# Two trains of zero products on TensorE in a two-layer adaLN kernel on eight cores

## The chip, the cores and the metric

One Trainium2 chip, all 8 of its cores, four on each die. Every core runs the same program on its own share of the work and none of them waits for another. The metric is the device time of one execution, in microseconds (us), which is that of its slowest core. TensorE is called PE here, VectorE DVE, ScalarE ACT, GpSimd POOL, SyncE SP.

## What is computed

Two transformer layers run one after the other over an input of 2 sequences with 1024 tokens of width 128. Both have the form below; 16 heads of width 8 each.

```python
h = _layernorm(x) * (1 + ca) + sa
x = x + ga * attention(h)
h = _layernorm(x) * (1 + cb) + sb
x = x + gb * feed_forward(h)
```

- First layer: causal attention with rotary positions; then a block that mixes the heads of one token with each other (`bthd,btgd->bthg`), and 8 experts, each a 128 by 128 matrix, which are all computed and weighted with a softmax gate.
- Second layer: full attention over 1024 tokens. Its scores are a product of queries and keys plus a product of 3-wide projections, `q_stp` with `cross(k3, v3)`. Then four rounds in which each token takes the best two of four experts (128 to 512 to 128).

## The kernel before

A sequence is shared by four cores. Each of them computes the whole first layer for its sequence, in 8 token tiles of 128, because the second attention needs keys and values of all tokens; of the second layer it computes 256 queries. The tiles form two halves of four, named by `g` (0 or 1), and four pairs.

The order of PE's work in the attentions and in what lies between them is made by a planner, `schedule()`, from costs, when the kernel is built. PE then runs through the list `plans[0]`. Every entry that writes PSUM takes one of the eight banks in a ring; `bank_of(x)` waits until the product that last lay in the bank has been read. The end of that list is, in this order: the experts of the last pair of tiles, `turn_x` of half 1, and then the products of half 1 for the second layer.

- `turn_x(g, b)` turns the normalised tokens of half `g` (four 128x128 transposes, line 824, through `turned`) into bank `b`. For half 1 it waits for `ln_xhat1` to reach 4, that is for DVE to write the last two tiles of `XH` (line 1426). For half 1 the bank is 7, which held an expert product before.
- `second_product` makes the products that follow: `a` and `b` (line 880), the queries (line 872), the keys (lines 877 and 879), `s` (line 875), the values (line 868). ACT copies the turned tokens to `hT` first (line 1185). ACT, DVE and POOL split keys, queries and `s` into three bf16 parts (lines 1206, 1213, 1467, 1813), and DMAs (line 690) put these into the layout `QT`, `KT` of the attention.
- After the list PE waits for the last readings of these products: `rest_ready1` at 5 (DVE) and `v_copied1` at 2 (ACT's copy of the values, line 1191). Then `attention(1)` begins with row maxima: `row_maxima` (line 916) writes one 128x512 product for each maximum that DVE takes (line 1507), and its first one waits for keys and queries to be in their layout.
- `idle_products(b, n, lo=0)` (line 812) makes `n` products of `STILL`, a tile of zeros, into bank `b`: 128 by 128 bf16 stationary, 512 columns, line 815. They signal nothing, and what they write isn't read. The kernel before has two such trains, both in the first layer: 22 of them ahead of its attention, 12 ahead of the second unit's row maxima.

Of the kernel before, what the change touches and what calls it, by code (L numbers as in the profile page):

```python
# [403 lines left out]
def build(nc, io, out):  # L404
    ctx = ExitStack()
    with ctx:
# [198 lines left out]
        for l in range(2):  # L605
            held = {}
            for k, x in enumerate(small[l]):
                ring = TURN if l or k < in_attention else ALL
                b = ring[(k if ring is TURN else k - in_attention) % len(ring)]
# [199 lines left out]
        def _(pe):  # L809
            mm, tr = nc.tensor.matmul, nc.tensor.transpose  # L810

            def idle_products(b, n, lo=0):

                for _ in range(n):
                    mm(PS[:, b, lo:512], STILL[:, 0:P], STILL[:, lo:512], start=True, stop=True)
# [6 lines left out]
            def turned(src, g, b):  # L822
                for t in range(GT * g, GT * g + GT):
                    last = tr(PS[:, b, P * (t % GT):P * (t % GT) + P], src[:, t, :], IDF)
                return last
# [30 lines left out]
                        transpose_group(1)  # L856

            def turn_x(g, b):
                pe.wait_ge(s["ln_xhat1"], 2 * g + 2)
                return turned(XH, g, b)  # L860

# [206 lines left out]
            def expert(which, b):  # L1068

                t, hf = which  # L1070
                if t == 0:
# [4 lines left out]
            forward = {"share": share, "attended": attended, "turn_h": turn_h, "turn_o": turn_o, "turn_n": turn_n, "latent": latent,  # L1076
                       "qkv": qkv, "sum_scores": sum_scores, "sum_values": sum_values, "out_product": out_product, "gate": gate,
                       "expert": expert, "turn_x": turn_x, "product": second_product}


# [16 lines left out]
            pe.wait_ge(s["scalar_read"], TOTAL[1])  # L1097
            pe.wait_ge(s["rest_ready1"], 5)
            pe.wait_ge(s["v_copied1"], 2)
            attention(1)  # L1100

            pe.wait_ge(s["dc_ready1"], 1)
# [919 lines left out]
```

## Time and profile before

| what | value |
|---|---|
| median of 3 runs | 458.41 us (457.68 to 459.11) |
| the profiled execution | 461.27 us |
| span of its slowest core, core 1 | 459.5 us |
| spans of the eight cores | 453.6 to 459.5 us |
| PE busy | 382.5 us, 83% of the span |
| DVE busy | 313.4 us, 68% |
| ACT busy | 212.7 us, 46% |
| PE's share of the chain that ended last | 52% |
| DVE's share of that chain | 22% |

Busy time says how long an engine had something in it. The chain of work that ended last goes back from the last instruction, at each step to what released it, so a piece of time that stands in it moves the end. The granted clock is the share of full speed that PE was given in a stretch: 1.00 is 2.4 GHz and 0.50 is 1.2 GHz, and no third level occurs in this profile; a value between them is a stretch in which the level changed. All rows are of core 1, the slowest, where the heading of a group names no other.

### The profile page before, as it was taken

The numbers are of one execution on the slowest core, as the hardware profiler recorded it, in microseconds if no ns is written. First come the engines' busy times: TensorE is split into PE (matmuls) and PEld (weight loads), VectorE is DVE, ScalarE is ACT, GpSimd is POOL, SyncE is SP. The second block draws the span as 40 slices with busy tenths as digits, with TensorE's granted clock in tenths as the row PEclk, the third lists the DMA queues.
The fourth block names the chain that finished last, engine by engine and source line by source line (L and its number), as shares of the span: only waits on it lengthen the run. The fifth ranks groups of instructions, "written<-read, shape, count | busy, mean of one in ns | idle before, by whom it ended". The sixth has DMA issues, their size and how long they took to land.

```text
span 459.5 us, 7138 instructions; the slowest of 8 cores (453.6 to 459.5 us)
## 1 busy us (share of the span) xinstructions
PE 382.5 (83%) x2472; PEld 207.3 (45%) x2472; DVE 313.4 (68%) x836; ACT 212.7 (46%) x410; POOL 100.9 (22%) x185
## 2 busy tenths in 40 slices
PE   1889959999998999998877898358887846888986
PEld 1432232232232357447455883111232215888985
DVE  3776727889898885783779548439887015766766
ACT  1330415557757754631313012130586854785874
POOL 4264186010111120320440053021221310000000
PEclk9997577999999999997779889575699776998989
DMA  7877000000000000005000110042002000000000
GB/s 194 202 176 188 2 1 9 10 10 6 2 9 1 9 1 1 9 6 61 0 0 1 34 36 5 1 109 102 1 5 97 5 4 1 1 1 1 2 0 13
DMA packets 12816, 15.13 MB, mean 33 GB/s; under 512 B 2507, under 2 KB 11691, under 8 KB 12268
## 3 DMA queue, kind: packets, MB, share of 16 engines
q1 hardware_dynamic: 12300, 14.26, 12.6%
q10 hardware_dynamic: 480, 0.42, 0.3%
q8 instruction: 20, 0.33, 0.3%
q14 instruction: 16, 0.13, 0.1%
HBM read 6.61 MB, written 0.13 MB: 15 GB/s over the span
## 4 chain that ended last, share of the span: by engine, by line
PE 52%; DVE 22%; issue 10%; ACT 7%; POOL 5%; DMA 2%; SPq 2%; POOLq 0%; ACTq 0%; DVEq 0%
PE PS L989 8%; PE PS L1052 7%; PE PS L916 6%; DVE NMA L1507 5%; PE PS L1045 4%; PE PS L958 3%; PE PS L963 3%; DVE X L1646 3%; SPq L690 2%; DVE NMB L1507 2%; PE PS L1120 2%; PE PS L1155 2%; ACT HMF L1368 2%; PE PS L1116 2%; ACT HMH L1371 2%
## 5 line engine op out<-in xcount | busy, mean ns | idle before, releaser
L1229 ACT ACTIVATE PB<-PS 128x1024 f32<-128x1024 f32 (+3 forms) x128 | 107.0, 866 | 57.3 <-PE PS L963 33.1
L916 PE MATMUL PS<-KT,QT 64*128 64x512 bf16 (+3 forms) x256 | 76.9, 386 | 11.9 <-DMA QT<-QP 4.8
L1504 DVE CUSTOM_DVE_ANT_0 CSV<-PS,CAUSAL 128x128 f32<-128x128 f32 (+3 forms) x128 | 56.1, 487 | 24.2 <-PE PS L916 23.3
L1507 DVE TENSOR_REDUCE NMA<-PS 128x1 f32<-128x512 f32 x96 | 60.0, 683 | 13.2 <-PE PS L916 13.2
L989 PE MATMUL PS<-PB,VA 128*32 128x256 f32 (+3 forms) x640 | 64.5, 478 | 2.0 <-ACT OT L1257 1.2
L916 PEld LDWEIGHTS PS<-KT,QT 64*128 64x128 bf16 x256 | 19.6, 95 | 76.1 <-DVE NMA L1507 21.4
L1368 ACT ACTIVATE HMF<-PS,COLS 128x256 f32<-128x256 f32 x64 | 32.1, 502 | 26.8 <-PE PS L1120 26.6
L958 PE MATMUL PS<-QT,KT 64*128 64x512 bf16 (+3 forms) x192 | 39.5, 345 | 0.2
L1733 DVE TENSOR_TENSOR HML<-HMF,HMH 128x256 fp32r<-128x256 f32 x64 | 26.1, 423 | 17.0 <-ACT HMH L1371 16.9
L1052 PE MATMUL PS<-PROD,PK 128*128 128x128 f32 x256 | 32.0, 289 | 2.3 <-DVE PROD L1596 2.2
L1052 PEld LDWEIGHTS PS<-PROD,PK 128*128 128x128 f32 x256 | 31.2, 204 | 5.5 <-issue 5.5
L1371 ACT ACTIVATE HMH<-PS,COLS 128x256 fp32r<-128x256 f32 x64 | 32.5, 507 | 0.0
L1116 PE MATMUL PS<-CTH,W1H 128*128 128x256 f32 x64 | 20.9, 326 | 4.9 <-DVE CTH L1748 3.6
L1239 ACT ACTIVATE NMT<-PS 48x128 bf16<-48x128 bf16 (+1 forms) x12 | 3.2, 268 | 42.0 <-PE PS L923 41.7
L1507 DVE TENSOR_REDUCE NMB<-PS 128x1 f32<-128x512 f32 x32 | 20.0, 683 | 3.1 <-PE PS L916 3.1
L989 PEld LDWEIGHTS PS<-PB,VA 128*32 128x32 f32 x640 | 13.0, 110 | 20.2 <-issue 10.6
L1120 PE MATMUL PS<-CTL,W1H 128*128 128x256 f32 x64 | 20.0, 312 | 1.1 <-DVE CTL L1753 1.1
L1646 DVE SCALAR_TENSOR_TENSOR X<-PS,GW,X 128x128 f32<-128x128 f32 x64 | 17.6, 344 | 3.6 <-PE PS L1074 3.4
L1117 PE MATMUL PS<-CTH,W1L 128*128 128x256 f32 x64 | 19.7, 308 | 0.0
L1596 DVE TENSOR_TENSOR PROD<-SCR,QF 128x2048 f32<-128x2048 f32 x8 | 18.3, 2284 | 1.8 <-ACT SCR L1310 1.7
L963 PE MATMUL PS<-LATER,IDB 128*128 128x128 bf16 x128 | 19.2, 235 | 0.0
L1116 PE MATMUL PS<-HMH,W2H 128*128 128x256 f32 x64 | 18.8, 294 | 0.0
(247 smaller groups left out, 670.9 us busy)
## 6 DMA issues: line engine op xcount, KB each, us to landing
KT<-KP SPq DMA_DIRECT2D x21, 128.0 KB, 3.9
CSV<-w SPq DMA_DIRECT2D x2, 1024.0 KB, 6.2
QT<-QP SPq DMA_DIRECT2D x12, 128.0 KB, 5.1
PK<-small SPq DMA_DIRECT2D x1, 1125.5 KB, 15.6
CSV<-rope SPq DMA_DIRECT2D x1, 1024.0 KB, 12.3
KT<-FILL SPq DMA_DIRECT2D x4, 256.0 KB, 12.8
PK<-first SPq DMA_DIRECT2D x1, 640.0 KB, 7.3
X<-x SPq DMA_DIRECT2D x2, 256.0 KB, 7.3
```

Source lines behind the costliest of these rows:

```text
L916: mm(PS[:, b, 0:wide], queries, KT[r:r + 64, c, 2 * q + r2, 0:wide], start=True, stop=True).then_inc(s[f"mx_full{l}"], 1)
L958: last = mm(PS[:, at + a, q0:HALF], KT[r:r + 64, j // GT, 2 * q + r2, P * (j % GT):P * (j % GT) + P], QT[r:r + 64, h, 2 * q + r2, q0:HALF] ...
L963: last = mm(PS[:, at + a, q0:q0 + P], IDB[:, :], LATER[:, :], start=False, stop=True)
L989: last = mm(PS[out_rows:out_rows + 32, 6, q0:w], VA[:, v0:v0 + 32], moving, start=first, stop=g == len(gs) - 1)
L1052: last = mm(PS[:, b, 0:P], IDF, PROD[:, 2 + i, P * g:P * g + P], start=g == 0, stop=g == H - 1)
L1116: mm(o, wh, xh, start=start, stop=False)
L1229: A(PB[:, n % 6, :, q0:512], PS[:, at:at + 2, q0:512], ACT.Exp, scale=scale).then_inc(s[f"exp_done{l}"], 1)
L1368: A(HMF[:, f, :], PS[:, 2 + f, 0:OWN], ACT.Gelu_apprx_tanh, bias=B1[:, e, f:f + 1])
L1371: A(HMH[:, k % (2 * FC), :], PS[:, 2 + f, 0:OWN], ACT.Gelu_apprx_tanh, bias=B1[:, e, f:f + 1]).then_inc(s["g_gelu"], 1)
L1504: V.tensor_tensor_reduce(spill, PS[:, b, 0:wide], CAUSAL[:, 512 - wide:512], 1.0, LOWEST, ALU.add, ALU.max, dst)\
L1507: V.tensor_reduce(dst, PS[:, b, 0:wide], AX.X, ALU.max).then_inc(s[f"vector_read{l}"], 1)
L1646: mix = V.scalar_tensor_tensor(X[:, u, :], PS[:, bank[0][task], P * e:P * e + P], GW[:, u, 4 * hf + e:4 * hf + e + 1], X[:, u, :], ALU.mul ...
```

## The change

Two calls are added, and nothing is taken away or moved.

```diff
             def turn_x(g, b):
+                if g == 1:
+                    idle_products(b, 20)
                 pe.wait_ge(s["ln_xhat1"], 2 * g + 2)
                 return turned(XH, g, b)
...
             pe.wait_ge(s["scalar_read"], TOTAL[1])
             pe.wait_ge(s["rest_ready1"], 5)
             pe.wait_ge(s["v_copied1"], 2)
+            idle_products(6, 12)
             attention(1)
```

The first train stands behind the wait for bank 7 and ahead of the wait for the last normalised tokens. The second stands behind the waits for the readings of the second layer's products and ahead of the wait for keys and queries, which is inside `attention(1)`.

## Rows read from the trace of the kernel before

**Rows 1.** Spans and mean granted clock of the cores, the slowest one.
```profile
core 1: 459.5 us, clock 0.877
```

**Rows 2.** Chain that ended last, 293 to 309 us: start, duration (us), what.
```profile
293.57 1.10 PE PS L824 x4
...
295.62 3.61 PE PS L880 x4
...
301.41 0.69 ACT KP L1206
...
308.27 0.63 PE PS L916 x2
```

**Rows 3.** PE in order of time: start, duration, instructions, [idle before <-releaser].
```profile
282.68 3.68 PE L1074 MATMUL PS<-WEG,hT 128*128 128x512 f32 x8
293.57 1.09 PE L824 MATMUL PS<-PK,XH 128*128 128x128 f32 x4 [7.22 <-DVE XH L1426]
...
302.27 1.16 PE L868 MATMUL PS<-PK,hT 128*128 128x128 f32 x8
308.27 1.01 PE L916 MATMUL PS<-KT,QT 64*128 64x512 bf16 x3 [4.84 <-DMA QT<-QP]
```

**Rows 4.** Stretches: length, PE busy (records), granted clock, DMA share, GB/s.
```profile
288.00:289.00 1.00, 0.00 (x0) 0.85 0.00 0
...
298.00:299.00 1.00, 1.00 (x2) 0.53 0.00 0
...
305.00:306.00 1.00, 0.00 (x0) 0.89 0.84 234
```

**Rows 5.** The two trains that the kernel has, PE in order of time.
```profile
25.68 4.91 PE L815 MATMUL PS<-STILL 128*128 128x512 bf16 x22
...
37.51 5.30 PE L815 MATMUL PS<-STILL 128*128 128x512 bf16 x12
```

**Rows 6.** Stretches behind those trains: busy times of PE, PEld, DVE, ACT, POOL; clock.
```profile
36.00:37.00 1.00, 0.90 (x3) 0.20 (x2) 1.00 (x5) 0.00 (x0) 0.28 (x2) 0.56 1.01 231
...
42.00:43.00 1.00, 1.00 (x5) 0.13 (x3) 0.00 (x0) 0.00 (x0) 0.00 (x0) 0.52 0.72 220
```

**Rows 7.** The same products for half 0, at full clock, PE in order of time.
```profile
241.51 0.60 PE L824 MATMUL PS<-PK,XH 128*128 128x128 f32 x4
243.07 1.96 PE L880 MATMUL PS<-hT,W 128*128 128x512 f32 x4 [0.96 <-ACT hT L1185]
```

**Rows 8.** ACT in order of time: its copy of the values.
```profile
304.39 0.57 ACT L1191 ACTIVATE VA<-PS 128x512 f32<-128x512 f32 x1
```

**Rows 9.** DVE in order of time: expert sums, row maxima, ends of three units.
```profile
279.68 4.10 DVE L1646 SCALAR_TENSOR_TENSOR X<-PS,GW,X 128x128 f32<-128x128 f32 x15 [0.51 <-PE PS L1074]
...
286.01 4.36 DVE L1646 SCALAR_TENSOR_TENSOR X<-PS,GW,X 128x128 f32<-128x128 f32 x16
...
308.89 4.88 DVE L1507 TENSOR_REDUCE NMA<-PS 128x1 f32<-128x512 f32 x8 [5.07 <-PE PS L916]
...
318.58 0.17 DVE L1511 TENSOR_TENSOR NM<-NMA,NMB 128x8 f32<-128x8 f32 x1
...
331.35 0.17 DVE L1511 TENSOR_TENSOR NM<-NMA,NMB 128x8 f32<-128x8 f32 x1
...
343.32 0.17 DVE L1511 TENSOR_TENSOR NM<-NMA,NMB 128x8 f32<-128x8 f32 x1
```

**Rows 10.** Line 916, 331 to 345 us, full clock: ns min/median/max, first and last start.
```profile
L916 PE MATMUL PS<-KT,QT x19: 386/387/387, 330.7 to 343.9; 64*128 64x512 bf16 x19
```

**Rows 11.** A shorter idle time of PE, in order of time, and the clock behind it.
```profile
253.30 4.88 PE L1052 MATMUL PS<-PROD,PK 128*128 128x128 f32 x27 [2.21 <-DVE PROD L1596]
...
254.00:255.00 1.00, 1.00 (x9) 1.00 (x9) 0.96 (x2) 0.00 (x0) 0.00 (x0) 0.79 0.76 212
```

**Rows 12.** Core 2: PE's idle time at 218 us, in order of time, and the clock.
```profile
221.31 0.66 PE L829 MATMUL PS<-PK,XH 128*128 128x128 f32 x2 [3.21 <-ACT XH L1283]
...
221.00:223.00 2.00, 1.69 (x4) 0.82 (x4) 1.96 (x8) 0.64 (x2) 0.65 (x1) 0.50 0.00 0
```

**Rows 13.** Core 3: the first product behind PE's idle time at 230 us; clock there.
```profile
231.27 4.95 PE L1045 MATMUL PS<-PROD,PK 128*128 128x256 f32 x14 [1.67 <-DVE PROD L1567]
...
231.00:232.00 1.00, 0.73 (x4) 0.68 (x5) 1.00 (x2) 0.00 (x0) 0.92 (x2) 1.00 0.00 0
```

## The prediction

> **What bounds the kernel now.** I read the list of cores first, then the chain of work that ended last, then PE in order of time around the two places, then the granted clock in stretches of 1 us. The slowest core, core 1, ran at a mean granted clock of 0.877 [rows 1], so about a quarter of its span was at the lower level. The reader should then look at two idle times of PE. In the first, PE ends the last expert products at 286.36 us (282.68 + 3.68) and does nothing for 7.22 us, until DVE has normalised the last tokens [rows 3]. The clock falls to half inside it, in the stretch from 288 to 289, and is full again only at the end of the one from 298 to 299 [rows 4]. In the second, PE ends the value products at 303.43 (302.27 + 1.16) and waits 4.84 us for queries to land [rows 3]; the clock falls in the stretch from 305 to 306 [rows 4]. What stands between the two is on the chain: four turns in 1.10 us, four records of line 880 in 3.61 us, then keys, ACT, a DMA, and the first row maximum at 308.27 [rows 2]. From 308.9 on it is DVE that sets the pace, 8 maxima in 4.88 us, 0.61 us each [rows 9].
>
> So the change can pay in one way: PE stays at its higher level over the turns and line 880, or over the row maxima. It can cost in one way: a train lasts longer than the wait that it fills.
>
> **First train: what it costs.** The kernel's own train of 22 took 4.91 us at the full clock, 0.22 us each, and its train of 12 took 5.30 us mostly at the lower level, 0.44 us each [rows 5]. PE is at full clock when it ends the experts (0.85 over the stretch from 288 to 289, so it was full before) [rows 4], so 20 products take 20 x 0.22 = 4.5 us and end at 290.8. The tokens are ready 7.22 us after 286.36, so 2.8 us of the wait are left and the train costs nothing. With the clock falling halfway (say ten products at 0.22 and ten at 0.44 us) it is 6.6 us, still inside 7.22. Only at 0.44 us for all 20 would it take 8.8 us and push the turns back by 1.6 us. The wait for bank 7 stands in the queue in both kernels; the slack of 2.8 us covers it as well. Behind the train only PE's own products are queued; no DMA is issued from that queue, and SP, ACT, DVE and POOL wait for nothing of the train. Does the train slow DVE, which reads PSUM for the expert sums beside it? Beside expert products DVE did 15 sums in 4.10 us, with PE idle 16 in 4.36 us [rows 9]: 0.273 us each both times. I take nothing.
>
> **First train: what it can gain.** The same turns and the same line 880 stand in the trace for half 0 at the full clock: 0.60 us and 1.96 us [rows 7], against 1.09 and 3.61 [rows 2, 3]. If the clock holds from 286 to 299 the gain is 0.49 + 1.65 = 2.1 us, all of it on the chain. The queries, keys and values behind are already at full clock on core 1. The lower bound of the gain is nothing, if the clock falls before the turns, because it then comes back when it did before.
>
> Which one? After the train PE is still idle for 2.8 us, then turns for 0.6, then waits 0.96 us for ACT's copy (the idle time of the same copy in half 0 [rows 7]) and only then has dense work. That is 4.3 us with 0.6 us of work. The nearest rows: after an idle time of 2.21 us the clock held at first, but fell in the stretch from 254 to 255, with PE at work again since 253.30 [rows 11]. After 3.21 us on core 2 it was at half from 221 on, before the first product [rows 12]. After 4.84 and 7.22 us it was at half as well [rows 3, 4]. The 2.8 us with the thin 1.5 us behind them are nearer to the 3.21 us than to anything that held. So I take that the clock falls at about the turns or the first product of line 880, on most cores. What is left is a part of the 0.49 us of the turns on some cores, and on a few a part of line 880. I take 0.5 us off the slowest core: the whole of one term, or a quarter of the sum.
>
> **Second train.** It can begin when ACT has copied the values, at 304.96 us (304.39 + 0.57) [rows 8], 1.53 us after PE's last product; the other waits in front of it are for readings that end before this. At 0.22 us each the 12 end at 307.6, ahead of 308.27, and cost nothing. If the clock falls in 305 to 306 as before, about 4 products are fast and 8 take 0.44 us: 4 x 0.22 + 8 x 0.44 = 4.4 us, they end at 309.4, and the row maxima start 1.1 us late. All at half: 5.3 us, 310.3, 2.0 us late. Queued behind the train is the whole second attention, and DVE waits for its first row maximum, so each of these microseconds is on the chain. Against that, PE's idle time before the train is 1.53 us, near the 1.67 us that on core 3 left the clock full [rows 13], so I take that it holds on most cores.
>
> What does it gain when it holds? The first maximum's product takes 0.63 us before [rows 2] and 0.39 us at full clock [rows 10]: 0.24 us. Behind it DVE is the bound at 0.61 us each, and PE at half clock keeps up with it. Does the clock then hold until the dense part of the second attention? The kernel's own first train answers that: it ended at 30.59, row maxima at DVE's pace followed, and the clock fell in the stretch from 36 to 37 [rows 5, 6]. From 308.9 to the first unit's end at 318.6 it is maxima alone [rows 9], so it falls there again. If it did hold, the second unit would take the 11.97 us of the third (331.35 to 343.32) instead of 12.77 (318.58 to 331.35), 0.8 us more [rows 9]. As sum for the second train I take +0.2 us on the slowest of eight cores: +1.1 on those where the clock falls under it, -0.24 elsewhere.
>
> **The sum.** -0.5 + 0.2 = -0.3 us. Against the profiled execution that is 461.27 - 0.3 = 461.0 us, with a span of 459.2; its own time lies 2.9 us over the median of the runs, and I carry the difference over to the median: 458.41 - 0.3 = 458.1 us. Less than 0.3% of the time, 1.4 us, is no change that a measurement of this kernel can tell; the chances below go by that.
>
> **Rivals.**
>
> 1. The clock holds through both idle times. For it: the remaining quiet after the train is 2.8 us instead of 7.22, and a gap of 2.21 us did not bring the clock down by its end [rows 11]. Against it: [rows 12], and the thin work behind. It gives -2.1 - 0.24 = -2.4, 456.1 us. The Trainium skill's page "TensorE: Matmul & The Clock Gate", section "Why this matters for your kernels", speaks for it: it advises to keep TensorE supplied and to leave no long idle gap between bursts, so that the clock isn't given back; by that rule taken alone both trains do their work and the result is this rival's.
> 2. The clock holds over the row maxima too, so that the second unit runs at full speed: 0.8 us more, 455.3 us. Against it stands the fall at 36 to 37 us under the same kind of work [rows 6].
> 3. Slower: the second train runs under a clock that falls beneath it. Its place is the stretch 305 to 306, where the clock fell before [rows 4]; it decides from the point where more than about 3 of the 12 products are at 0.44 us (12 x 0.22 = 2.6 us in a room of 3.31 us). For it: 1.53 us of quiet, then new products for less than 1 us before the fall, and the slowest of eight cores sets the time. Price 1.1 to 2.0 us on that core, with nothing gained from the first train: 459.5 to 460.4 us, 460.2 as its value.
> 4. The change doesn't do what it says: products of zeros don't hold the clock. The first train then ends inside its wait as worked out above, the second is mostly at half: +1.1 to +2.0, 460.0 us. Against it: at the end of the kernel's train of 12 (37.51 to 42.81) the clock rose [rows 5, 6].
>
> **How the numbers follow.** The forecast has 0.55, with a range of its own from 457.1 to 459.4 us. Rival 1 has 0.22, rival 2 0.06, rival 3 0.13, rival 4 0.04. Faster by over 0.3% (below 457.0): rivals 1 and 2 and a little of the forecast, 0.30. Slower by over 0.3% (above 459.8): most of rival 3, half of rival 4, and a rest of the forecast, 0.15. Within 0.3%: 0.55. The range must take in rival 1 and the lower half of rival 3, and leaves out rival 2 and the upper end of 3: 455.8 to 460.0 us.
>
> **What would show it.** In the profile of the changed kernel: 20 records of line 815 from about 286.4 that take about 4.5 us and leave about 2.8 us of idle time ahead of line 824; the clock at half again somewhere from 292 to 296; line 880's four records near 3.6 us, not 1.96; 12 records of line 815 at about 305, ending ahead of the row maxima, and DMA, not PE, as what the row maxima waited for; the clock at half again well before the first unit's end. It would be wrong if line 880 took under 2.5 us on most cores (rival 1), if the first row maximum followed the train without a gap (rival 3), or if the stretch from 320 to 329 were at full clock (rival 2).

## The result and the profile after

The changed kernel takes 461.22 us in the median of 16 runs, the kernel before, run beside it, 459.09: a ratio of 1.0042, interval 1.0026 to 1.0058. By that ratio the change costs 1.9 us. The forecast was 458.1 us in a range up to 460.0: the measured time lies above the range, and the sign of the difference was missed. Medians are over all runs; ratios and means of spans use fast runs alone, those in which neither die as a whole was in its slower state.

The profiled execution of the changed kernel is its fastest (459.23 us, span 457.4), the one of the kernel before (461.27, span 459.5 [rows 1]) was among its slower ones. The two spans therefore can't be set against each other. Below I compare stretches of one core with the same stretch of another; several of them repeat to some hundredths of a microsecond.

One caution for the experiments. In six of the sixteen later profiles a pair of neighbouring cores ran, for most of the time from 278 to 439 us, at a third level of the granted clock, 0.81. A unit of the attention takes 12.8 us there instead of 11.96, while DVE and ACT are no slower: DVE's maxima of line 1507 take 683 ns in the mean on both kinds of core. Such cores are called disturbed below and left out of the readings of stretches. Padded kernel of the experiments, one stretch (length, busy time of PE, PEld, DVE, ACT, POOL, clock, DMA share, GB/s) on core 0 and then on core 2:

```profile
336.00:348.00 12.00, 10.85 (x109) 3.35 (x109) 9.51 (x17) 8.86 (x13) 3.64 (x7) 0.81 0.11 27
...
336.00:348.00 12.00, 10.35 (x121) 3.85 (x113) 10.05 (x18) 8.80 (x11) 3.56 (x7) 1.00 0.26 93
```

The slowest core of the changed kernel with its mean granted clock, and one row of its DMA queues (packets, megabytes, share of time), to which I come back:

```profile
core 1: 457.4 us, clock 0.907
...
q8 instruction: 20, 0.33, 0.3%
```

PE in order of time, changed kernel, core 1, around both trains. It answers to [rows 3].

```profile
280.93 3.68 PE L1076 MATMUL PS<-WEG,hT 128*128 128x512 f32 x8
284.45 4.48 PE L815 MATMUL PS<-STILL 128*128 128x512 bf16 x20
291.74 0.66 PE L824 MATMUL PS<-PK,XH 128*128 128x128 f32 x4 [2.81 <-DVE XH L1429]
293.36 3.27 PE L882 MATMUL PS<-hT,W 128*128 128x512 f32 x4 [0.96 <-ACT hT L1188]
...
302.89 2.75 PE L815 MATMUL PS<-STILL 128*128 128x512 bf16 x12 [1.68 <-ACT VA L1194]
307.43 0.59 PE L918 MATMUL PS<-KT,QT 64*128 64x512 bf16 x3 [1.79 <-issue]
```

The first train takes 4.48 us and leaves 2.81 us of idle time; the turns take 0.66 us instead of 1.09 [rows 3]. Line 882 (880 before) takes 3.27 us, where [rows 7] have 1.96 at the full clock. The second train ends 1.79 us ahead of the row maxima.

The granted clock of the same core in stretches: length, busy time of PE, PEld, DVE, ACT, POOL (with records), clock, DMA share, GB/s. It answers to [rows 4, 6].

```profile
293.00:294.00 1.00, 0.64 (x2) 0.43 (x3) 0.00 (x0) 0.21 (x1) 0.00 (x0) 0.92 0.00 0
294.00:295.00 1.00, 1.00 (x3) 0.48 (x2) 0.00 (x0) 0.03 (x1) 0.00 (x0) 0.50 0.00 0
...
297.00:298.00 1.00, 1.00 (x4) 0.57 (x3) 0.44 (x2) 0.47 (x1) 0.00 (x0) 0.87 0.00 0
...
310.00:311.00 1.00, 0.58 (x3) 0.12 (x2) 1.00 (x3) 0.00 (x0) 0.00 (x0) 0.96 0.08 21
311.00:312.00 1.00, 1.00 (x2) 0.18 (x2) 1.00 (x2) 0.00 (x0) 0.00 (x0) 0.50 0.11 28
```

The clock holds over the turns and falls in the first products of line 882; it holds over the second train and falls in the row maxima. Both are as forecast. On all eight cores the first fall lies between 290 and 294 us, on core 4 ahead of the turns and on the other seven 0.2 to 0.5 us into line 882. The time at half clock is much shorter than before, but it now lies wholly on dense work. The same core, kernel before, then changed kernel:

```profile
289.00:298.00 9.00, 3.47 (x7) 1.89 (x8) 3.21 (x14) 1.07 (x2) 0.93 (x2) 0.50 0.00 1
...
294.00:297.00 3.00, 3.00 (x6) 1.34 (x5) 0.33 (x1) 0.69 (x1) 0.00 (x0) 0.50 0.00 0
```

PE worked 3.47 us at half clock in the first stretch, and 3.00 in the second.

So around the trains the kernel did what was forecast, and the time was lost elsewhere. I cut each core's trace at the same landmarks in both kernels. Means of the eight cores, before and after: last expert product to turns 7.22 and 7.12 us; turns with their copy 2.05 and 1.67; line 880 to 879 5.86 and 5.87; values to first row maximum 4.96 and 5.28; first unit's maxima 10.31 and 10.10; second unit 12.77 and 12.58; two further units 11.96 each in both. The last unit, from the end of its maxima to the first product of line 1103 (now 1106), is the stretch with the widest spread between cores: 19.47 to 21.89 us before, 20.03 to 21.52 after. Its mean is the same in this pair of profiles (20.70 and 20.76 us), and one pair doesn't show a loss; but no core of the changed kernel reaches the short end. Two cores, kernel before, core 0, then changed kernel, core 1; the unit takes 19.51 and 20.67 us:

```profile
354.61 0.22 DVE L1511 TENSOR_TENSOR NM<-NMA,NMB 128x8 f32<-128x8 f32 x1
374.12 1.22 PE L1103 MATMUL PS<-DCM,PK 64*128 64x256 f32 x2 [4.50 <-DVE DCM L1685]
...
354.47 0.17 DVE L1514 TENSOR_TENSOR NM<-NMA,NMB 128x8 f32<-128x8 f32 x1
375.14 1.22 PE L1106 MATMUL PS<-DCM,PK 64*128 64x256 f32 x2 [4.44 <-DVE DCM L1688]
```

What separates a short last unit from a long one is when the second layer's w2 has been loaded into CSV. SP issues it 6.62 us ahead of the end of the last maxima, on every core of both kernels; ACT's conversions of it stand in ACT's queue ahead of copies and exponentials of the last unit. ACT in order of time, kernel before, core 0, a core where the load is early:

```profile
352.83 0.63 ACT L1262 ACTIVATE W2H<-CSV 128x512 fp32r<-128x512 f32 x1 [0.87 <-DMA CSV<-w]
...
356.75 0.27 ACT L1239 ACTIVATE NMT<-PS 24x128 bf16<-24x128 bf16 x1 [0.56 <-PE PS L923]
```

The same rows, changed kernel, core 1:

```profile
354.05 0.63 ACT L1265 ACTIVATE W2H<-CSV 128x512 fp32r<-128x512 f32 x1 [2.23 <-DMA CSV<-w]
...
357.83 0.27 ACT L1242 ACTIVATE NMT<-PS 24x128 bf16<-24x128 bf16 x1 [0.41 <-PE PS L925]
```

The load was issued at 347.98 and at 347.85 us. ACT waits 0.87 us for it in the first, 2.23 us in the second, and what is queued behind moves with it: the copy NMT starts 8.77 us after the issue in one and 9.98 us in the other. The DMA view of both, from the issue on for 4.41 us: packets, megabytes and share by queue, then the issue with its microseconds to landing. Kernel before, core 0:

```profile
q1 hardware_dynamic: 155, 1.06, 63.1%
...
CSV<-w SPq DMA_DIRECT2D x1, 1024.0 KB, 4.8
```

Changed kernel, core 1:

```profile
q1 hardware_dynamic: 147, 1.02, 67.9%
q8 instruction: 1, 0.02, 2.2%
...
CSV<-w SPq DMA_DIRECT2D x1, 1024.0 KB, 6.2
```

The same megabyte lands 1.4 us later, and a packet of another queue stands in the window: q8, kind "instruction". It has 20 packets per run, of 16,384 bytes each, which take 0.9 to 1.9 us. They come 254 to 257 of PE's products, weight loads and waits apart in the mean, on every core of the kernel before, the changed kernel and two of the experiments, so q8 brings PE's code. The prediction had no such term. Whether this packet is the cause is what the experiments ask.

### The profile page after: what moved, and what is told of

Same layout as the page of the kernel before. It is cut to its first block, busy times and chain, and to the rows that moved or that the text cites. A ratio compares the mean times of both kernels' runs of the same rounds, so it can differ in the third digit from the quotient of the medians.

```text
span 457.4 us, 7201 instructions; the slowest of 8 cores (454.3 to 457.4 us)
## 1 busy us (share of the span) xinstructions
PE 382.2 (84%) x2504; PEld 206.7 (45%) x2504; DVE 314.1 (69%) x836; ACT 212.6 (46%) x410; POOL 101.1 (22%) x185
## 4 chain that ended last, share of the span: by engine, by line
PE 52%; DVE 22%; issue 10%; ACT 7%; POOL 4%; DMA 2%; SPq 2%; ACTq 0%; POOLq 0%; DVEq 0%
PE PS L991 8%; PE PS L1054 7%; PE PS L918 7%; DVE NMA L1510 5%; PE PS L1047 4%; PE PS L960 3%; PE PS L965 3%; DVE X L1649 3%; ACT HMF L1371 2%; PE PS L1123 2%; PE PS L1158 2%; PE PS L815 2%; PE PS L1076 2%; PE PS L1119 2%; SPq L690 2%
## 5 line engine op out<-in xcount | busy, mean ns | idle before, releaser
L991 PE MATMUL PS<-PB,VA 128*32 128x256 f32 (+3 forms) x640 | 63.1, 468 | 2.0 <-ACT OT L1260 1.2
L991 PEld LDWEIGHTS PS<-PB,VA 128*32 128x32 f32 x640 | 12.8, 109 | 19.8 <-issue 10.9
L1902 POOL TENSOR_SCALAR ST<-MV 128x2 f32<-128x2 f32 x8 | 6.1, 759 | 58.0 <-DVE MV L1418 57.9
```

The lines of the kernel that those rows point to most:

```text
L991: last = mm(PS[out_rows:out_rows + 32, 6, q0:w], VA[:, v0:v0 + 32], moving, start=first, stop=g == len(gs) - 1)
```

## The experiments

Two theories were written down. **P** (place of the code): 40 more instructions of PE (20 products, 20 weight loads) ahead of the last attention move a fetch into the w2 load, whatever the products do. **C** (clock or work): what the zero products do to the clock, or the time that they take, sets later steps otherwise.

### One train alone, both, and none

`e1_first` leaves out the second call, `e2_second` the first, `e3_both` is the changed kernel and `e4_before` the kernel before.

```diff
# e1_first
-                    idle_products(b, 12)
# e2_second
-                    idle_products(b, 20)
```

> Only the train of 20 ahead of the last turned tokens. If the first train is what costs (it lasts beyond its wait, or what it does to the clock later costs more than it brings), the ratio to the kernel before is near that of the whole change, 1.004. If it brings what the changed kernel's profile shows of it (line 824 and the copy behind it 1.62 us instead of 2.05), it is -0.4 us, a ratio of 0.999, and the second train has the loss.

> Only the train of 12 ahead of the second attention. If it is what costs, by ending after the keys and queries are in or by moving the clock's later falls, the ratio is 1.004 to 1.006 and on the slow cores the row maxima start over 6 us after the last value product (4.6 to 5.3 us in the kernel before). If it is free, the ratio is 1.000 with 0.2 us off the first unit's maxima.

> The changed kernel again, for the spread of its cores on the chip of the other three. If the loss is real and belongs to the change, the ratio is 1.003 to 1.006, and the slowest core of the profile shows it in one stretch between the last expert product and the end; if the eight cores only differed by where the clock's changes fell, the mean span of the cores is no longer than before.

> The kernel before against itself: a ratio of 1.000, between 0.998 and 1.002, with the spans and clocks of each core in every run, which the theories need as a measure: how far the slowest core lies above the mean when nothing is changed. Both theories expect 2 to 3 us.

Measured, all on one chip with the kernel before beside them (459.95 us): first alone 461.89 us, ratio 1.0047 (1.0030 to 1.0063); second alone 459.47, 0.9986 (0.9968 to 1.0005); both 460.51, 1.0022 (1.0004 to 1.0039); the kernel before against itself 459.77, 1.0001 (0.9985 to 1.0017). Instead of the slowest core one can take the mean of all eight spans, which is quieter: against 455.57 us before, the first alone stands at +1.28, the second alone at -0.66, both at +0.53 and the kernel before against itself at +0.16 us, each with 0.4 to 0.5 us of uncertainty to either side (95%).

So the loss belongs to the first train, the one that lies wholly inside its wait. PE in order of time, first alone, core 0:

```profile
286.61 4.48 PE L815 MATMUL PS<-STILL 128*128 128x512 bf16 x20
293.90 0.66 PE L824 MATMUL PS<-PK,XH 128*128 128x128 f32 x4 [2.81 <-DVE XH L1428]
```

The train is as in the changed kernel, and the turns with their copy are 0.43 us shorter on every core (1.62 against 2.05). But the last unit takes 21.11 us in the mean against 19.97 in `e4_before`, +1.14 (20.06 with the second train alone, 21.18 with both). In its DMA view from 348.9 us:

```profile
q8 instruction: 1, 0.02, 1.0%
...
CSV<-w SPq DMA_DIRECT2D x1, 1024.0 KB, 6.1
```

The load takes 6.1 us to land, as in the changed kernel. The 0.43 us won and 1.14 us lost leave +0.7 of the +1.28 us; one profiled execution is too few to place the rest.

### Twenty products of one column

To tell P from C, the first train keeps its number of instructions and loses its work: each product has one column. The second train is left out.

```diff
-                    idle_products(b, 20)
+                    idle_products(b, 20, 511)
-                    idle_products(b, 12)
```

> The first train with products of 1 column instead of 512: the same 20 weight loads and 20 products on PE, almost no work and no hold on the clock. No second train. Theory P (place of the code: the 40 more instructions shift the point at which PE's instruction stream is fetched, and the fetched packet now meets the load of the second expert weights in the last unit of the attention): as slow as the full first train, ratio 1.004 to 1.006, and the first conversion of those weights on ACT over 5.2 us after the load's issue on nearly all cores. Theory C (what the full products do, to the clock or to DVE beside them, costs later): ratio 0.999 to 1.001 and that conversion at 4.7 to 5.1 us on most cores, as before.

PE in order of time, one-column train, core 0, then the first product after the last unit:

```profile
285.06 0.64 PE L815 MATMUL PS<-STILL 128*128 128x1 bf16 x20
292.35 1.11 PE L824 MATMUL PS<-PK,XH 128*128 128x128 f32 x4 [6.65 <-DVE XH L1428]
...
375.93 1.22 PE L1105 MATMUL PS<-DCM,PK 64*128 64x256 f32 x2 [4.50 <-DVE DCM L1687]
```

The train takes 0.64 us, PE idles 6.65 us, and the turns with their copy take 2.07 us, as before: nothing is done to the clock there. Yet the last unit takes 20.46 to 22.15 us, 21.50 in the mean. DMA view from the issue of the load, the same core:

```profile
q1 hardware_dynamic: 149, 1.03, 66.6%
q8 instruction: 1, 0.02, 1.3%
...
CSV<-w SPq DMA_DIRECT2D x1, 1024.0 KB, 6.2
```

That is the picture of the changed kernel, brought about by 0.64 us of work. C falls for this loss. In the time of the slowest core it shows less sharply, below what P forecast: 463.24 us against 462.49, ratio 1.0018 (0.9989 to 1.0046). It was run again on another chip:

> The first train with 1-column products again, without the second. Theory P: ratio 1.003 to 1.006, the first conversion of the second expert weights over 5.2 us after the load's issue on all cores. Theory C: 0.999 to 1.001.

463.64 us against 462.76, 1.0030 (0.9991 to 1.0069); last unit 21.02 us in the mean. Both ratios lie above one, neither interval excludes it. The mean of the eight spans does: +0.95 us in the first comparison and +0.89 in the second, each with 0.6 us to either side. From the last expert product to the first product of line 1103 the traces have 90.44 us in the mean of both, against 89.40 in the two of the kernel before. So the loss is there in the times too.

### More instructions instead of fewer

If P holds, still more instructions must move the fetch out of the load again. Both trains stay, and 20 one-column products go ahead of the first.

```diff
+                    idle_products(b, 20, 511)
                     idle_products(b, 20)
```

> Both trains of the changed kernel, and ahead of the first one 20 products of one column more (0.65 us in a wait of 7.2). PE's fetch points move on by another 40 instructions. Theory P: near the load of the second expert weights the fetched packet now comes and goes before the load's first packet, so the first conversion is back at 4.7 to 5.1 us after the issue on most cores and the stretch behind it at 19.5 us on most; ratio 0.997 to 1.000, against 1.002 to 1.004 for the changed kernel. Theory C: no difference from the changed kernel, or slower by the added work.

> The changed kernel on the chip of the other three: ratio 1.002 to 1.005, the conversion over 5.2 us after the load's issue on all cores.

DMA view of the padded kernel, core 5, from the issue of the load at 344.47 us for 4.43 us:

```profile
q1 hardware_dynamic: 153, 1.06, 67.6%
...
CSV<-w SPq DMA_DIRECT2D x1, 1024.0 KB, 4.9
```

Its ACT in order of time, with the wait for the load:

```profile
349.42 0.63 ACT L1266 ACTIVATE W2H<-CSV 128x512 fp32r<-128x512 f32 x1 [0.98 <-DMA CSV<-w]
```

There is no q8 packet in the window, the load lands in 4.9 us, and ACT waits 0.98 us. The last unit takes 19.43 to 19.57 us on all six undisturbed cores, against 20.92 in the mean of the changed kernel on the same chip (`e14_both`, 19.89 to 21.83). Forty more instructions shorten this stretch by 1.4 us. In the time of the slowest core it doesn't show, and neither ratio is where P put it: 463.31 us, 1.0004 (0.9970 to 1.0038), beside 463.59, 1.0010 (0.9971 to 1.0049). In the mean of the eight spans the padded kernel is 1.03 us shorter than the changed one, with 1.2 us to either side, which doesn't exclude zero; there is a second loss, below.

Over all runs, the start of ACT's first conversion after the issue: without the first train (before, `e4_before`, `e2_second`) 4.70 to 5.09 us on 14 of 24 cores; with 40 or 64 more instructions (the changed kernel three times, `e1_first` and the one-column train twice) at least 5.27 us on all 48; with 104 more, 4.69 to 4.96 on the undisturbed six. The q8 packet comes at +4.2 to +5.8 us after the issue in the first group, where the load is nearly over, at +0.9 to +3.8 us in the second, and ahead of the load's first packet in the third. Two things make the load late, and they can be told apart. From its first packet to its landing it takes 3.7 to 4.1 us on 23 of 24 cores in the first group (5.5 on one), 4.3 to 6.0 on all 48 in the second, 3.7 to 4.0 on all eight in the third; the means are 3.97, 4.93 and 3.83 us. Its first packet, mostly 1.0 us after the issue, comes 1.3 to 2.5 us after it on 9 of 24 and on 10 of 48 cores: that is no matter of the trains.

### The load taken out of the way

The w2 load gets a place of its own, next to w1's, so that it can be issued at the start of the second attention, some 34 us earlier. Nothing of the computation changes.

```diff
+        W2RAW = over.enter_context(nc.sbuf_tensor("W2RAW", [P, E1 * F1], F32))
-            return WRAW[:, F1 * e:F1 * e + F1], hi, lo
+            return (WRAW if n < E1 else W2RAW)[:, F1 * e:F1 * e + F1], hi, lo
-                    if x[0] == "reload":
-                        sp.wait_ge(s["w_split"], E1)
-                        load(WRAW[:, :], io["w2"], "raw_loaded")
             load(WRAW[:, :], io["w1"], "raw_loaded")
+            load(W2RAW[:, :], io["w2"], "raw2_loaded")
-                    act.wait_ge(s["raw_loaded"], 16 * (x[1] // E1 + 1))
+                    act.wait_ge(s["raw_loaded" if x[1] < E1 else "raw2_loaded"], 16)
```

It was run without trains (`e6_own_before`, `e9_own_before`), with the first (`e7_own_first`), with both (`e8_own_both`, `e10_own_both`, `e16_own_both`) and with the second (`e11_own_second`, `e15_own_second`).

> The kernel before, but the second expert weights are loaded into a place of their own at the start of the second attention, 42 us ahead of where they were issued, so nothing waits for that load. Both theories: some cores of the kernel before waited for it (conversion up to 6.6 us after the issue), so a little faster, ratio 0.996 to 0.999. It is the measure for the next two.

> The same with the first train of 20. Theory P: the cost of the first train is gone, against the same kernel without it (e6_own_before) -0.5 to 0 us. Theory C: it stays 1.9 us slower than that one.

> The same with both trains. Theory P: 64 more instructions bring PE's fetch among the DMAs of keys and queries on some cores (row maxima over 6 us after the last value product), so it keeps a loss of its own there: -0.5 to +0.5 us against e6_own_before. Theory C: +1.3 us against it or more.

> The second expert weights in a place of their own again, no train, for times that the last chip did not give clearly. From the stretch that it shortens (end of the fourth unit's row maxima to the end of the attention, 19.5 us on all cores instead of 19.5 to 21.9): -0.6 us, ratio 0.997 to 0.9995.

> The same with both trains. Theory P: as fast as e9 or up to 0.5 us faster (0.4 of the turns and 0.2 of the first maxima gained, about 0.4 lost where PE's fetched packet meets the keys), ratio 0.996 to 0.9995. Theory C: 1.003 or more against e9.

> The same with the second train alone. If its gain (ratio 0.9986 with an interval that reached 1.0005) and that of the load add up: 1.0 to 1.3 us off the kernel before, ratio 0.9965 to 0.9985. If the second train only gained by where its 24 instructions put PE's fetch relative to that load, it gives nothing here: as e9.

> The second weights in a place of their own, second train alone: ratio 0.996 to 0.999, the best of the four if the first train brings only the 0.4 us of its turns.

> The same with both trains: ratio 0.996 to 0.999; within 0.1% of e15 (0.4 us gained at the turns, about as much lost on the cores where PE's fetch meets the keys).

In all eight runs the last unit takes 19.43 to 19.63 us on every undisturbed core, 54 of them, with or without the first train. DMA view of `e7_own_first`, core 0, in the stretch where the load was, then its ACT in order of time:

```profile
q8 instruction: 1, 0.02, 1.6%
q1 hardware_dynamic: 11, 0.01, 0.8%
```

```profile
352.27 0.62 ACT L1264 ACTIVATE W2H<-W2RAW 128x512 fp32r<-128x512 f32 x1
...
357.12 0.27 ACT L1241 ACTIVATE NMT<-PS 24x128 bf16<-24x128 bf16 x1 [1.26 <-PE PS L925]
```

The q8 packet is there, ACT's conversion stands without a wait, and the unit isn't longer. So the longer last unit is wholly the matter of this load. It was long on some cores of the kernel before as well, with the load late because its first packet began late (three of the four such cores of its first profile; on core 5 the load itself was slow, with no q8 packet before its last microsecond and a half). Times, each against the kernel before beside it:

| kernel | us | ratio (interval) |
|---|---|---|
| own place, no train | 460.33 | 0.9969 (0.9937 to 1.0001) |
| the same, again | 460.17 | 0.9967 (0.9935 to 0.9999) |
| own place, first | 462.44 | 0.9982 (0.9949 to 1.0015) |
| own place, both | 463.62 | 0.9997 (0.9959 to 1.0035) |
| the same, again | 462.51 | 0.9982 (0.9933 to 1.0032) |
| the same, again | 463.44 | 1.0001 (0.9964 to 1.0039) |
| own place, second | 461.21 | 0.9973 (0.9927 to 1.0019) |
| the same, again | 459.88 | 0.9955 (0.9925 to 0.9986) |

Not all went as P said. With the first train the median is 2.1 us above that of the same kernel without a train, where P had at most 0; but the ratios differ by 0.0013 with overlapping intervals, and the means of the eight spans are equal, 456.11 and 456.12 us (0.7 us to either side). With both trains the ratios are 0.0028 and 0.0015 above those without trains and 0.0009 and 0.0046 above those with the second alone, three times more than P had forecast; the next heading has what the traces show of it.

The best is the last, faster than the kernel before: 459.88 us against 462.57. PE in order of time in it, core 0:

```profile
302.20 1.16 PE L868 MATMUL PS<-PK,hT 128*128 128x128 f32 x8
305.26 2.54 PE L815 MATMUL PS<-STILL 128*128 128x512 bf16 x11 [1.90 <-ACT VA L1192]
308.37 0.59 PE L916 MATMUL PS<-KT,QT 64*128 64x512 bf16 x3 [0.57 <-issue]
```

With both trains the same kernel stays near one three times. The traces show why.

### A second loss, with both trains only

With both trains the row maxima start 5.7 to 6.5 us after the value products, instead of 4.4 to 5.5, on 3 or 4 of 8 cores: 1, 4 and 6 in the changed kernel, 0, 5 and 6 in `e3_both`, 0, 2, 3 and 5 in `e14_both`. It is there with the load in its own place too (3, 5 and 6 in `e10_own_both`, 1, 5 and 7 in `e16_own_both`, 5 in `e8_own_both`), and on no undisturbed core with one train or none. Two disturbed cores have it without a q8 packet there (core 4 of `e11_own_second`, core 1 of the padded kernel), and their cause is open. Two cores of the changed kernel side by side, DMA view from 303.5 to 305.5 us. Core 1, where the maxima are late:

```profile
q10 hardware_dynamic: 379, 0.34, 57.7%
q1 hardware_dynamic: 317, 0.14, 26.5%
q8 instruction: 1, 0.02, 4.2%
...
QT<-QP SPq DMA_DIRECT2D x1, 64.0 KB, 4.3
```

Core 2, where they are not:

```profile
q10 hardware_dynamic: 313, 0.28, 48.4%
q1 hardware_dynamic: 407, 0.18, 32.9%
...
QT<-QP SPq DMA_DIRECT2D x1, 64.0 KB, 2.6
```

And core 2's PE in order of time, ahead of its row maxima:

```profile
305.86 0.59 PE L918 MATMUL PS<-KT,QT 64*128 64x512 bf16 x3 [0.44 <-issue]
```

The idle time ahead of the maxima is 0.44 us there and 1.79 on core 1, with the trains alike (2.75 us on both). The queries' last 64 KB land in 2.6 us without and in 4.3 us with a q8 packet among them. The profile puts the wait down to "issue", but on all eight cores of the changed kernel the maxima start 0.1 us after that landing, late or not. In the padded kernel the packet has moved ahead of the value products on five cores, and the three undisturbed of them start in 4.50 to 4.84 us; on the three where it still comes 2.8 to 3.6 us behind them they start after 5.68, 6.65 and 6.67 us. In all profiles with both trains the packet comes 2.5 to 3.6 us behind the value products on the 20 undisturbed cores that start late and on none of the other 30. This rests on the place of the packet core by core; no kernel was built for this loss alone.

## Why the prediction was wrong

**First train: what it costs.** The size and the slack were right: 4.48 us measured for 4.5, 2.81 us of idle time left for 2.8, turns never delayed. The step that failed is the sentence behind them: "Behind the train only PE's own products are queued; no DMA is issued from that queue, and SP, ACT, DVE and POOL wait for nothing of the train", and with it "the train costs nothing". It looked at what a train occupies in time, and not at what it adds to the program. The 40 instructions move PE's code packet into the w2 load 60 us later, ACT waits for the load with the last unit's work behind it, and that unit grows: by 1.1 us in the mean of the four profiles taken side by side (20.02 to 21.15), by 0.8 over all nine with and without the train (20.24 to 21.08). The one-column train (the same without the work), the padded kernel (more instructions, no longer unit) and the load's own place (the same train, no longer unit) show that it is the place of the code together with this load. That the delay goes by way of the shared DMA engines is read from the coincidence of the packets, and not proved by itself. The Trainium skill's page "Runtime: NRT & Kernel Launch", section "Instruction fetch mechanics", says that an engine's instructions are refilled in blocks of 16 KiB, 256 instructions each, over a DMA queue of its own, while the engine executes. The trace agrees: 20 packets of 16,384 bytes, one for 254 to 257 of PE's products, weight loads and waits. The page adds that the fetch is hidden by the pace of dispatch. For PE itself nothing here speaks against that; for ACT, which waited for the load, the measured 0.87 and 2.23 us decide.

**First train: what it gains.** Taken 0.5 us; measured 0.43 on the turns and their copy on seven cores of the changed kernel, and nothing at line 880 (5.87 against 5.86 us from there to 879). That the clock would not last was right, but the choice between the rows was less clear than the prediction made it. On seven cores it held over the turns and fell 0.2 to 0.5 us into the dense products; that is later than in [rows 12], at half before the first product, and nearer to [rows 11], where it fell within 1.7 us of the new products. Rival 1 is refuted for this kernel: the clock fell on all eight cores. It isn't out of the question on single ones: of the 66 undisturbed cores in all profiles with the full first train, three had line 880 in 1.96 us (core 7 of `e10_own_both`, cores 2 and 7 of the padded kernel). The Trainium skill's page "TensorE: Matmul & The Clock Gate", section "Why this matters for your kernels", advises to leave no long idle gap, so that the clock is kept; the rows here say that cutting a gap of 7.22 us to 2.81 was not enough for it.

**Second train.** It holds its clock on every core (2.75 us for 12, as the 0.22 us each of [rows 5]) and ends ahead of the row maxima, so rival 3 and rival 4 are refuted. The first unit's maxima gained 0.21 us, forecast 0.24. The clock then fell in the row maxima on all eight cores (308.7 to 310.9 us), against rival 2. It also came back sooner, on cores 5 and 7 at 322 to 323 us, and there the second unit took 11.7 us instead of 12.8: the size that rival 2 had, on two of eight cores, by another way. The +0.2 us taken for the slowest core was on the wrong side: the second train alone gave -0.66 us in the mean of the cores. Of that the 0.21 us are accounted for; where the rest comes from the intervals don't show. Only beside the first train does it cost, through the second loss.

**The sum.** The terms around the trains were about what was forecast, and the missing term was larger than all of them: +0.8 to +1.1 us on the last unit, and some +1.3 us (1.79 - 0.44) on three or four cores' row maxima, with the slowest of eight cores more often one that has either. It brought +1.9 us in one comparison and +1.0 and +0.5 in two others (1.0022 and 1.0010). How the slowest core's time divides between the two stays open, and so does why the load's first packet is late on some cores of the kernel before.

## What to carry to other kernels

An instruction put into an idle time is free there, and still part of the program: look where the instruction fetches of that engine fall (the "instruction" queues of the profile) and which tight loads they share the DMA engines with. To tell a cost of work from a cost of place, keep the number of added instructions and take their work away, and then add more of them. The remedy here was not to tune the trains, but to give the tight load its own buffer and issue it early; then the code can lie where it likes.

## What was unexpected of the hardware

- PE's code comes in packets of 16 KB over a DMA queue, 20 in a run with 2504 products and 2504 weight loads, 0.9 to 1.9 us each. That q8 is PE's is concluded from two things: its packets keep 254 to 257 of PE's instructions between them in the mean, and they move when instructions of PE are added.
- One such packet within the 1 MB load goes with 1.0 us more from its first packet to its landing (4.93 us in the mean of 48 cores against 3.97 of 24); beside 64 KB of queries with 1.7 us (4.3 against 2.6).
- Twenty one-column products (0.64 us) lengthened the last unit as much as twenty full ones (4.48 us): 21.50 and 21.02 us against 21.11. Adding twenty more to both trains brought it back to 19.48.
- The granted clock had a third level, 0.81, on pairs of neighbouring cores with the other cores of their die at full or half: from about 278 to 439 us in six of the eighteen profiles, and for 4 us or so near 25 us in two more (`e1_first`, `e4_before`).
